# Attention with a routed expert layer: the experts two steps earlier in the last batch, their first row tiles loaded ahead, and the last combine moved behind the last quotient

## The chip, the core and the metric

One Trainium2 chip, one core. The metric is the device time of one execution in microseconds; lower is better. Engines are called by their names in the profile: PE is TensorE, DVE is VectorE, ACT is ScalarE, POOL is GpSimd, SP is SyncE, which here only issues DMAs.

## What is computed

The input is 8 batches of 512 rows of 128 numbers. Each row is normalized, and the result is the input plus an attention layer plus a mixture of experts, both of the normalized row. Everything is float32.

```python
x = L0_attn_x                                    # (8, 512, 128)
xn = _layernorm(x, axis=-1)
x = x + _L0_attn_ref(xn, W_Q, W_K, W_V, W_O) + _L0_ffn_ref(xn, Wg, W1, W2, W3)

# attention: 16 heads of 8, rotary embedding, softmax, output projection
scores = jnp.einsum('bhqd,bhkd->bhqk', q, k) / math.sqrt(HEAD_DIM)
ctx = jnp.einsum('bhqk,bhkd->bhqd', jax.nn.softmax(scores, axis=-1), v)
jnp.einsum('bld,ed->ble', ctx.transpose(0, 2, 1, 3).reshape(B, L, D_MODEL), W_O)

# experts: 8 of them, hidden width 352, the best two of each row with their weights
w, idx = jax.lax.top_k(jax.nn.softmax(xt @ Wg.T, axis=-1), 2)
w = w / (w.sum(axis=-1, keepdims=True) + 1e-20)
h = silu(einsum('td,ehd->teh', xt, W1)) * einsum('td,ehd->teh', xt, W3)
y = sum over the two chosen experts of w * (h @ W2.T)
```

## The kernel before

**Steps.** The order of the work is written out by hand. Every engine runs the same `pipeline` (L296): batches b from -2 to 7 with 16 steps each, and 5 more steps behind the last batch, here called (8, 0) to (8, 4). A step of the attention handles one group of 4 heads (g = s // 4) and one block of 128 keys (kb = s % 4): TensorE makes 4 score matmuls (L584), ScalarE 4 exponentials (L753), and TensorE multiplies the probabilities of the step before with the values (L619, in two halves). The maxima that the softmax subtracts are found two groups ahead: 4 more matmuls for a step (L597) and two reductions on VectorE (L990), each of 1024 columns. There are no maxima left to find from step (7, 8) on, and from there a step uses four banks for scores (`wide`).

**Shared uses.** One bank (7) serves the small work in turn, in the order of the list `USES`, each waiting until the one before has emptied the bank (`misc_emptied`). Of the last batch these are: maxT at steps 1, 5 and 9 (TensorE transposes the maxima, ScalarE copies them to `mrow`, L726, and SyncE sends them with four small DMAs, L419, to the query stack, where the scores of the group that begins three steps later read them), ctxT at steps 2, 6, 10, 14 and (8, 2) (TensorE transposes a finished context, L503, VectorE divides it: reciprocal L953 and quotient L955), ctxnT at step 3 and (8, 3) (transposes, L507, and a copy on ScalarE, L728), and the output projection at step 4 and (8, 4) (L510), whose result VectorE adds to `x_sb` (L963). A batch's last context, ctxnT and output fall into the steps 2 to 4 of the next batch.

**Routing.** From batch 3 on VectorE works out for every row its two experts and a slot. GpSimd then scatters the normalized rows to `slots` in DRAM, ordered by expert, 64 indirect DMAs of 128 rows (L1312); by the table `SENDS` the last of them is issued in step (7, 2). The semaphore `second_sent` counts the second half of them.

**Experts.** Behind step (7, `EXPERTS_AT`) every engine leaves the steps and runs the 71 row tiles of the experts: SyncE loads a tile of 128 rows (L467, four buffers), TensorE transposes it (L668), multiplies it with the two first matrices of its expert (L673, 12 matmuls, whose weights ScalarE has copied to a fixed place, L830), ScalarE applies silu (L844), VectorE multiplies (L1169), TensorE applies the last matrix (L685), VectorE copies the result (L1162), and GpSimd scatters it to `results` in DRAM (L1335). Each tile's work is interleaved with its neighbours'. TensorE waits before it for the bank's uses up to that step, for the probabilities and for the maxima.

**Results.** At the steps `RESULTS_AT` and at step 9 SyncE loads the results of two batches each (`load_results`, "results 0" to "results 3", four of 1 MB); it waits first until the last scatter has landed. GpSimd adds those of batch 0 (L1325, L1329) and VectorE those of batches 1 to 7 (`combine`, L1142, eight instructions for a batch, one batch a step at steps 9 to 15). SyncE stores a batch when it is combined; the last batch is stored behind its output add, which waits for all combines.

Of the kernel before, what the change touches and what calls it, by code (L numbers as in the profile page):

```python
# [31 lines left out]
P = 128  # L32
B, L, D = 8, 512, 128
H, HD = 16, 8
NT = L // P
TILES = B * NT
# [4 lines left out]
STEPS = GROUPS * NT  # L41
# [20 lines left out]
DVE_COMBINES = [c for c in range(B) if c not in POOL_COMBINES]  # L62
# [22 lines left out]
                SENDS[(_b, _s)] = range(_n, _n + _m)  # L85
                _n += _m
assert _n == 2 * TILES
EXPERTS_AT = 5
RESULTS_AT = (6, 8)


def active(b, use):
# [35 lines left out]
def block_kernel(nc, x, w_q, w_k, w_v, w_o, w_g, w1, w2, w3, cos_t, sin_t, ones_rows, out):  # L128
    with ExitStack() as ctx:
        def sb(name, shape, dt=F32):  # L130
            return ctx.enter_context(nc.sbuf_tensor(name, shape, dt))

        def sem(name):
            return ctx.enter_context(nc.semaphore(name))
# [71 lines left out]
        xt = [sb(f"xt{i}", [P, ROW]) for i in range(4)]  # L206
# [15 lines left out]
        slots = nc.dram_tensor("slots", (SLOT_TILES * P, ROW), F32).ap()  # L222
# [28 lines left out]
        first_sent, second_sent, dest_moved = [sem("first_sent0"), sem("first_sent1")], sem("second_sent"), sem("dest_moved")  # L251
        xt_loaded = [sem(f"xt_loaded{i}") for i in range(4)]
# [14 lines left out]
        def wait(eng, semaphore, value):  # L267


            if not isinstance(value, int):  # L270
                value = eng.to_reg(value)
                eng.wait_ge(x_first, 16)
            eng.wait_ge(semaphore, value)
# [22 lines left out]
        def pipeline(eng, step, experts):  # L296


            for b in range(-2, B):
                for s in range(STEPS):  # L300
                    step(b, s, 0)
                    if (b, s) == (B - 1, EXPERTS_AT):
                        experts()
# [24 lines left out]
        def _(sp):  # L328
# [59 lines left out]
            def step(b, s, d):  # L388

                if s == 0 and -1 <= b < B - 1 and b != 0:  # L390
                    write_parts(b + 1, d)
                if s == 2 and -1 <= b < B - 1 and b != 0:
                    load_stacks(b + 1, d)
                if (b, s) == (-1, 14):
                    write_parts(1, 0)
                if (b, s) == (0, 2):
                    load_stacks(1, 0)
                if (b, s) == (-1, 3) or s == 7 and 0 <= b < B - 2:
                    turn_pairs(0, b + 2)
                if (b, s) == (-1, 3) or s == 11 and 0 <= b < B - 2:  # L400
                    turn_pairs(1, b + 2)
                if s == 7 and 0 <= b + 1 < E:
                    load_expert(b + 1, d)
                if s == 6 and 0 <= b < 4:

                    wait(sp, consts, CONSTANTS)
                    quarter = SLOT_TILES // 4
                    for i in range(0, quarter, BLANKS):
                        first = at((quarter * b + i) * P, quarter * P, d)
                        sp.dma_start(slots[bass.ds(first, BLANKS * P)].rearrange("(t p) n -> p t n", p=P),  # L410
                                     blank[:]).then_inc(slots_blank, 16)
                for u in USES:
                    if u[0] == s and u[2] == "maxT" and active(b, u):
                        grp, n = GROUPS * b + u[3], use_no(b, "maxT", u[3], d)
                        wait(sp, misc_emptied, n + 1)
                        pb = (b + u[3] // GROUPS) % 2
                        for j in range(G):
                            first = HALF * (j % 2) + ROWS
                            sp.dma_start(q_st[pb][first:first + MTERMS, 2 * (u[3] % GROUPS) + j // 2, :],  # L419
                                         mrow[MTERMS * j:MTERMS * (j + 1), :]).then_inc(max_rows, 16)  # L420

                if (b, s) == (B - 1, RESULTS_AT[0]):
                    load_results(range(0, 1))
                if (b, s) == (B - 1, RESULTS_AT[1]):
                    load_results(range(1, 2))
                if (b, s) == (B - 1, 9):
                    load_results(range(2, 4))
                if (b, s) == (B - 1, 12):
                    store_batches()
# [21 lines left out]
            def store_batches():  # L451

                for c in range(B - 1):
# [3 lines left out]
                        sp.wait_ge(combined, DVE_COMBINES.index(c) + 1)  # L457
                    sp.dma_start(out_dram[c], x_sb[:, NT * c:NT * (c + 1), :]).then_inc(stored, 16)

            def experts():  # L460
                wait(sp, second_sent, 16 * TILES)

                def tile(j, d):

                    if not peeled(j, d, 4):
                        wait(sp, xT_copied, d + (j - 3))
                    sp.dma_start(xt[j % 4][:], slots[bass.ds((d + j) * P, P), :]).then_inc(  # L467
                        xt_loaded[j % 4], 16)

                expert_loop(sp, tile)  # L470

# [8 lines left out]
        def _(pe):  # L480
# [164 lines left out]
            def experts():  # L645
# [3 lines left out]
                pe.wait_ge(misc_emptied, 1 + max(ORDER[(B - 1,) + u[2:]] for u in USES  # L649
                                                 if active(B - 1, u) and u[0] <= EXPERTS_AT))  # L650
                pe.wait_ge(probs_made, 4 * (STEPS * (B - 1) + EXPERTS_AT + 1))
                pe.wait_ge(max_found, 2 * min(STEPS * B, STEPS * (B - 1) + EXPERTS_AT + 1 + 2 * NT))

# [61 lines left out]
        def _(act):  # L715
# [101 lines left out]
            def experts():  # L817
# [15 lines left out]

                act.wait_ge(pv_done, STEPS * (B - 1) + EXPERTS_AT)
                for j in (0, 1, 2):
# [22 lines left out]
        def _(dve):  # L858
# [122 lines left out]
            def step(b, s, d):  # L981
                g, kb = s // NT, s % NT
                grp = GROUPS * b + g + 2

                def reduce(half):

                    pr, qb = divmod(2 * kb + half, NT)
                    m = 2 * (NT * grp + kb) + half
                    dve.wait_ge(max_scores, at(m + 1, 2 * STEPS, d))
                    nc.vector.tensor_reduce(negm[:, g % 2, qb, 2 * pr:2 * pr + 2],  # L990
                                            ps_m[:, 2 * half:2 * half + 2, :], axis=AX.X, op=ALU.max,
                                            negate=True).then_inc(max_found, 1)

                if 0 <= grp < GROUPS * B:
                    if kb == 0 and grp >= 2:
                        dve.wait_ge(max_split, at(grp - 1, GROUPS, d))
                    reduce(0)
                if (b, s) == (-2, 0):
                    layer_norm(-2, 0)
                if 6 <= s < 10 and 0 <= b + 1 < B - LATE - 2 and b >= 0:  # L1000
                    layer_norm(b + 1, d, (s - 6,))
                if (b, s) == (-1, 14):
                    layer_norm(0, d)
                if (b, s) == (-2, 6):
                    layer_norm(-1, 0)
                if (b, s) == (-1, 6):
                    dve.wait_ge(x_rest, 16 * (B - 3))
                    statistics(2)
                    nc.vector.tensor_scalar(neg_mean[:], mv[:, TILES - LATE * NT:, 0], -1.0, None,
                                            ALU.mult).then_inc(means_known, 1)  # L1010
                for u in uses(b, s, "A"):
                    shared(b, u, d)
                if 0 <= grp < GROUPS * B:
                    reduce(1)
                if (b, s) == (-1, 7):
                    statistics(3)
                if (b, s) == (0, 1):
                    norms(3)
                r = STEPS * (b - ROUTE) + s
                if r == 5:  # L1020
                    shift_logits()
                if r == 7:
                    scores()
                if 8 <= r < 14:
                    choose((r - 8) // 3, (r - 8) % 3)
                for u in uses(b, s, "B"):
                    shared(b, u, d)
                if ROUTED_AT - 8 < r <= ROUTED_AT:
                    find_slots(r - ROUTED_AT + 7)
                if r == ROUTED_AT + 4:  # L1030
                    weigh()
                i = STEPS * (b - B + 1) + s - 2 * NT - 1
                if 0 <= i < len(DVE_COMBINES):
                    combine(DVE_COMBINES[i])


            chain = [0]
# [98 lines left out]
            def combine(c):  # L1136
                dve.wait_ge(y_loaded[c // 2], 32)

                for k in (0, 1):
                    for t in range(NT):  # L1140
                        x_t = x_sb[:, NT * c + t, :]
                        last = nc.vector.scalar_tensor_tensor(x_t, result(c, k)[:, t], r_w[:, k, NT * c + t:NT * c + t + 1],  # L1142
                                                              x_t, op0=ALU.mult, op1=ALU.add)
                    if k == 0:
                        then(last)
                last.then_inc(combined, 1)
# [232 lines left out]
```

## Time and profile before

| | us |
|---|---|
| median of 3 runs | 626.87 (622.89 to 627.27) |
| the profiled execution | 624.26 |
| its span, first to last instruction | 622.3 |
| TensorE busy | 559.3 (90%) |
| VectorE busy | 480.7 (77%) |
| ScalarE busy | 418.4 (67%) |
| GpSimd busy | 251.5 (40%) |
| mean granted TensorE clock | 0.952 |

The shares are means over very different stretches: up to about 425 us attention steps, where VectorE is the busiest beside TensorE; from 430 to 584 us the experts, where TensorE works without a gap; then the last ten attention steps with the combines, and the end. The rows further below are from the places where one stretch passes into the next. A time in them is counted from the span's start.

### The profile page before, as it was taken

The numbers are of one execution on the slowest core, as the hardware profiler recorded it, in microseconds if no ns is written. First come the engines' busy times: TensorE is split into PE (matmuls) and PEld (weight loads), VectorE is DVE, ScalarE is ACT, GpSimd is POOL, SyncE is SP. The second block draws the span as 40 slices with busy tenths as digits, with TensorE's granted clock in tenths as the row PEclk, the third lists the DMA queues.
The fourth block names the chain that finished last, engine by engine and source line by source line (L and its number), as shares of the span: only waits on it lengthen the run. The fifth ranks groups of instructions, "written<-read, shape, count | busy, mean of one in ns | idle before, by whom it ended". The sixth has DMA issues, their size and how long they took to land.

```text
span 622.3 us, 14512 instructions
## 1 busy us (share of the span) xinstructions
PE 559.3 (90%) x4931; PEld 298.2 (48%) x4932; DVE 480.7 (77%) x872; ACT 418.4 (67%) x792; POOL 251.5 (40%) x400
## 2 busy tenths in 40 slices
PE   4468999999999998999999999996999999999984
PEld 2223333333333332232333333334999999999522
DVE  6987899799799789999988999984445454544585
ACT  1323878777787775578777888885566666656692
POOL 4234035025106203312775787760344444444330
PEclk9755999999999999799999999998999999999997
DMA  6564554762671672352175258111222222222384
GB/s 193 142 129 104 105 131 99 124 131 64 136 150 25 153 140 56 80 123 62 36 179 113 70 142 180 51 45 26 57 64 60 64 63 63 64 63 57 89 205 140
DMA packets 66733, 61.88 MB, mean 99 GB/s; under 512 B 7996, under 2 KB 60732, under 8 KB 65324
## 3 DMA queue, kind: packets, MB, share of 16 engines
q1 hardware_dynamic: 62360, 52.30, 37.0%
q0 software_dynamic: 4320, 8.89, 4.9%
q8 instruction: 32, 0.52, 0.4%
q14 instruction: 21, 0.17, 0.1%
HBM read 28.78 MB, written 28.32 MB: 92 GB/s over the span
## 4 chain that ended last, share of the span: by engine, by line
PE 62%; DVE 14%; ACT 13%; issue 5%; DMA 3%; SPq 2%; POOL 1%; ACTq 0%; POOLq 0%; DVEq 0%
PE ps L673 15%; PE ps L584 13%; PE ps L619 12%; ACT probs L753 10%; PE ps L685 8%; DVE negm L990 6%; PE ps L503 2%; PE ps L597 2%; PE ps L527 2%; PE ps L531 2%; DVE x_sb L1142 1%; PE ps L510 1%; PE ps L668 1%; ACT ctx_sb L809 1%; PE ps L498 1%
## 5 line engine op out<-in xcount | busy, mean ns | idle before, releaser
L753 ACT ACTIVATE probs<-ps 128x512 f32<-128x512 f32 x512 | 280.3, 598 | 86.6 <-PE ps L584 80.4
L990 DVE TENSOR_REDUCE negm<-ps 128x2 f32<-128x1024 f32 x256 | 307.1, 1221 | 33.2 <-PE ps L597 26.0
L597 PE MATMUL ps<-k_st,q_st 48*128 48x512 bf16 x512 | 171.4, 405 | 11.6 <-DVE negm L990 11.6
L584 PE MATMUL ps<-q_st,k_st 51*128 51x512 bf16 x512 | 173.9, 390 | 5.4 <-ACT probs L753 0.7
L619 PE MATMUL ps<-probs,v_st 128*32 128x256 f32 x2048 | 165.1, 394 | 9.5 <-ACT ctx_sb L809 4.3
L673 PE MATMUL ps<-xn,probs 128*118 128x128 f32 x852 | 107.2, 276 | 0.0
L1335 POOL DMA_INDIRECT results<-v_stage,y_to x71 | 68.1, 959 | 96.5 <-DVE v_stage L1162 94.2
L673 PEld LDWEIGHTS ps<-xn,probs 128*118 128x118 f32 x852 | 100.9, 186 | 0.0
L584 PEld LDWEIGHTS ps<-q_st,k_st 51*128 51x128 bf16 x512 | 40.3, 93 | 124.9 <-ACT probs L753 90.1
L1169 DVE TENSOR_TENSOR parts<-rest,ps 118x384 f32<-118x384 f32 x71 | 39.4, 555 | 77.9 <-PE ps L673 70.0
L619 PEld LDWEIGHTS ps<-probs,v_st 128*32 128x32 f32 x2048 | 41.2, 108 | 90.0 <-issue 82.5
L1312 POOL DMA_INDIRECT slots<-rows,slot x64 | 62.2, 972 | 20.8 <-issue 15.1
L1255 POOL CAST msplit<-negm 128x16 bf16<-128x16 f32 x32 | 6.8, 214 | 153.3 <-DVE negm L990 153.3
L830 ACT COPY probs<-w_sb 128x704 f32 x71 | 55.2, 779 | 19.2 <-PE ps L673 18.6
L844 ACT ACTIVATE rest<-ps 118x384 f32<-118x384 f32 x71 | 34.9, 491 | 44.8 <-PE ps L673 44.8
L685 PE MATMUL ps<-w_sb,parts 117*128 (+1 forms) x426 | 59.2, 275 | 0.6 <-DVE v_stage L1162 0.6
L685 PEld LDWEIGHTS ps<-w_sb,parts 117*128 117x128 f32 (+1 forms) x426 | 53.1, 191 | 0.8 <-issue 0.8
L597 PEld LDWEIGHTS ps<-k_st,q_st 48*128 48x128 bf16 x512 | 39.0, 94 | 19.1 <-DVE negm L990 17.1
L1285 POOL TENSOR_TENSOR rope_a<-rope_a,rest 128x512 f32<-128x512 f32 x14 | 17.8, 1270 | 45.4 <-DMA rest<-rope_b 41.8
L726 ACT COPY mrow<-ps 12x512 bf16<-12x512 bf16 x32 | 17.9, 559 | 11.3 <-PE ps L498 11.3
L668 PE MATMUL ps<-ident,xt 128*128 128x128 f32 x71 | 19.9, 280 | 5.9 <-DMA xt<-slots 5.4
L503 PE MATMUL ps<-ident,ctx_sb 128*128 128x128 f32 x128 | 21.0, 286 | 0.8 <-ACT ctx_sb L809 0.8
(154 smaller groups left out, 459.5 us busy)
## 6 DMA issues: line engine op xcount, KB each, us to landing
terms<-parts SPq DMA_DIRECT2D x32, 192.0 KB
q_st<-terms SPq DMA_DIRECT2D x14, 384.0 KB, 5.6
k_st<-terms SPq DMA_DIRECT2D x14, 384.0 KB, 9.2
slots<-blank SPq DMA_DIRECT2D x12, 387.0 KB, 5.9
xt<-slots SPq DMA_DIRECT2D x71, 64.5 KB, 1.8
terms<-parts SPq DMA_DIRECT2D x32, 128.0 KB
rest<-rope_b SPq DMA_DIRECT2D x56, 64.0 KB, 2.0
w_sb<-in_w SPq DMA_DIRECT2D x16, 176.0 KB
```

Of the source, the lines that this page charges most:

```text
L584: nc.tensor.matmul(score_bank(b, s, j), k_st[par][own, h // 2, kb * P:(kb + 1) * P], q_st[par][own, h // 2, :], start=True, stop=True).the ...
L597: last = nc.tensor.matmul(ps_m[:, 2 * half + hh, :], q_st[mb][own, 2 * mg + pr, qb * P:(qb + 1) * P], k_st[mb][own, 2 * mg + pr, :], start ...
L619: last = nc.tensor.matmul(ps_ctx[32 * j:32 * j + 32, cols], v_st[pb][:, pk, G * pg + j, :], probs[:, 4 * (ps_ % 2) + j, cols], start=(pk = ...
L673: last = nc.tensor.matmul(ps[0:WIDE, 2 * (j % 2) + k, c * P:(c + 1) * P], w_now[j % 2][:, HID * k + c * STRIDE:HID * k + c * STRIDE + WIDE ...
L685: last = nc.tensor.matmul(ps[:, 5, 0:D], hidT[j % 2][0:m, c * P:(c + 1) * P], w2_sb[0:m, bass.ds(e, 1), c, :].rearrange("p a n -> p (a n)" ...
L753: nc.scalar.activation(probs[:, n % 8, :], score_bank(b, s, j), ACT.Exp, scale=float(HD) ** -0.5).then_inc(probs_made, 1)
L830: nc.scalar.copy(w_now[j % 2].rearrange("p (k n) -> p k n", k=2), w13_sb[:, bass.ds(e, 1), :, :].rearrange("p a k n -> p (a k) n")).then_i ...
L844: nc.scalar.activation(gate[j % 2][0:WIDE], ps[0:WIDE, 2 * (j % 2), 0:CHUNKS * P], ACT.Silu).then_inc(gate_made, 1)
L990: nc.vector.tensor_reduce(negm[:, g % 2, qb, 2 * pr:2 * pr + 2], ps_m[:, 2 * half:2 * half + 2, :], axis=AX.X, op=ALU.max, negate=True).th ...
L1169: nc.vector.tensor_tensor(hidT[j % 2][0:WIDE], gate[j % 2][0:WIDE], ps[0:WIDE, 2 * (j % 2) + 1, 0:CHUNKS * P], ALU.mult).then_inc(hid_made, 1)
L1312: nc.gpsimd.indirect_dma_start(out=slots, out_offset=bass.IndirectOffsetOnAxis(ap=slot[:, k, t:t + 1], axis=0), in_=rows[:, t, :], in_offs ...
L1335: nc.gpsimd.indirect_dma_start(out=results, out_offset=bass.IndirectOffsetOnAxis(ap=y_to[j % UNROLL][:], axis=0), in_=y_sb[j % 4], in_offs ...
```

## The change

The experts stand behind step (7, 3) and not behind (7, 5), so that steps 4 and 5 of the last batch run behind them. SyncE loads the first four row tiles at the end of step (7, 2), where it now waits for the last scatter of rows. Results 0 and 1 are loaded at steps 4 and 6 and not at 6 and 8; results 2 and 3 stay at step 9. VectorE combines batches 1 to 6 at steps 8 to 13, one step earlier than before, and batch 7 at step (8, 3), behind the quotient of the last context, and not at step (7, 15).

```diff
-EXPERTS_AT = 5
-RESULTS_AT = (6, 8)
+EXPERTS_AT = 3
+RESULTS_AT = (4, 6)
...
+                if (b, s) == (B - 1, EXPERTS_AT - 1):
+                    sp.wait_ge(second_sent, 16 * TILES)
+                    for j in range(4):
+                        load_rows(j, 0)
                 if (b, s) == (B - 1, RESULTS_AT[0]):
                     load_results(range(0, 1))
...
+            def load_rows(j, d):
+                sp.dma_start(xt[j % 4][:], slots[bass.ds((d + j) * P, P), :]).then_inc(xt_loaded[j % 4], 16)
+
             def experts():
-                wait(sp, second_sent, 16 * TILES)
 
                 def tile(j, d):
 
                     if not peeled(j, d, 4):
                         wait(sp, xT_copied, d + (j - 3))
-                    sp.dma_start(xt[j % 4][:], slots[bass.ds((d + j) * P, P), :]).then_inc(
-                        xt_loaded[j % 4], 16)
+                        load_rows(j, d)
...
-                i = STEPS * (b - B + 1) + s - 2 * NT - 1
-                if 0 <= i < len(DVE_COMBINES):
+                i = STEPS * (b - B + 1) + s - 2 * NT
+                if 0 <= i < len(DVE_COMBINES) - 1:
                     combine(DVE_COMBINES[i])
+                if (b, s) == (B, 3):
+                    combine(DVE_COMBINES[-1])
```

## Rows read from the trace of the kernel before

**Rows 1.** Chain of waits into the experts: start us, us, what.
```profile
428.51 1.81 DMA xt<-slots
...
431.82 2.56 PE ps L673 x12
434.60 2.47 PE ps L673 x12
...
437.85 1.31 PE ps L673 x12
```
**Rows 2.** Chain of waits in the tail.
```profile
595.27 0.73 SPq L419
598.66 6.22 DMA rope_a<-results
...
616.72 2.09 PE ps L510 x8
```
**Rows 3.** Timeline, TensorE at the entry: start us, us, engine, line, operation [idle before, releaser].
```profile
416.79 0.66 PE L507 MATMUL ps<-ident,ctxn 128*128 128x128 f32 x4
...
417.91 0.64 PE L619 MATMUL ps<-probs,v_st 128*32 128x256 f32 x8
...
419.83 1.16 PE L510 MATMUL ps<-woT,ctxnT 128*128 128x128 f32 x8
...
424.34 0.64 PE L619 MATMUL ps<-probs,v_st 128*32 128x256 f32 x8
430.37 0.48 PE L668 MATMUL ps<-ident,xt 128*128 128x128 f32 x1 [5.39 <-DMA xt<-slots]
...
439.00 0.27 PE L668 MATMUL ps<-ident,xt 128*128 128x128 f32 x1
```
**Rows 4.** Timeline, other engines: last scatters of rows and of results, ctxnT copy.
```profile
416.08 0.96 POOL L1312 DMA_INDIRECT slots<-rows,slot  x1 [0.30 <-issue]
...
418.77 0.59 ACT L728 COPY ctxnT<-ps 128x512 f32<-128x512 f32 x1
...
584.04 0.96 POOL L1335 DMA_INDIRECT results<-v_stage,y_to  x1 [0.55 <-DVE v_stage L1162]
...
586.39 0.38 SPq L449 DMA_DIRECT2D y_first<-results  x1
```
**Rows 5.** Busy time by stretch: stretch, length, PE, PEld, DVE, ACT, POOL, PEclk, DMA, GB/s.
```profile
245.00:250.00 5.00, 3.44 (x27) 0.83 (x27) 4.93 (x7) 3.39 (x6) 1.05 (x4) 0.91 0.23 52
...
417.75:418.00 0.25, 0.25 (x8) 0.09 (x8) 0.00 (x0) 0.20 (x1) 0.00 (x0) 1.00 0.13 33
...
418.60:425.00 6.40, 6.13 (x60) 2.53 (x60) 5.47 (x6) 5.09 (x11) 0.86 (x4) 1.00 0.00 0
425.00:430.40 5.40, 0.03 (x1) 0.04 (x1) 0.70 (x1) 3.49 (x5) 0.00 (x0) 0.97 0.09 25
430.40:434.30 3.90, 3.37 (x15) 3.10 (x16) 0.70 (x4) 0.49 (x1) 0.00 (x0) 0.50 0.28 70
...
612.00:614.90 2.90, 0.00 (x0) 0.00 (x0) 2.81 (x11) 0.00 (x0) 0.00 (x0) 0.91 0.33 94
```
**Rows 6.** Timeline, VectorE and TensorE in the tail.
```profile
604.91 1.14 DVE L1142 SCALAR_TENSOR_TENSOR x_sb<-y_first,r_w,x_sb 128x128 f32<-128x128 f32 x4 [1.66 <-DMA rope_a<-results]
...
609.36 0.25 DVE L953 RECIPROCAL ctx_r<-ps 128x16 f32<-128x16 f32 x1
...
609.86 1.13 DVE L1142 SCALAR_TENSOR_TENSOR x_sb<-y_first,r_w,x_sb 128x128 f32<-128x128 f32 x4
...
614.30 0.25 DVE L953 RECIPROCAL ctx_r<-ps 128x16 f32<-128x16 f32 x1
...
611.26 0.63 PE L503 MATMUL ps<-ident,ctx_sb 128*128 128x128 f32 x4 [0.80 <-ACT ctx_sb L809]
614.93 1.11 PE L507 MATMUL ps<-ident,ctxn 128*128 128x128 f32 x4 [3.04 <-DVE ctxn L955]
```
**Rows 7.** Who waited for whom, behind the experts: us in total, times, longest.
```profile
PEld ps L584 <- DMA q_st<-mrow: 0.6, 1, 0.6
```

## The prediction

> **What bounds the kernel now.** I read four views, in this order. The page first: TensorE is busy 90% of the span, so only stretches where it stands still, or runs at its lower clock, can give much. Then the chain of waits, at the two places where the change cuts in. At the way into the experts [rows 1] it leaves TensorE: behind step 5 of the last batch it runs through SyncE, which sends four maxima DMAs, and then through the load of the first row tile (1.81 us from 428.51), and only then into the expert matmuls. Those four DMAs and what they wait for fill the time from 424.98 (below) to 428.51. The reader is to see too that the first two groups of 12 expert matmuls take 2.56 and 2.47 us and the later ones 1.31. In the tail [rows 2] it goes through SyncE's maxima DMAs of step 9, through the load of the third pair of results (6.22 us), through VectorE's combines and into the last projection, whose eight matmuls take 2.09 us.
>
> Third, the timeline at both places. At the entry [rows 3] TensorE ends step 3 at 417.91 + 0.64 = 418.55 and step 5 at 424.34 + 0.64 = 424.98, and its first expert transposition starts at 430.37 behind 5.39 us of waiting. At the end [rows 6] the last context's transposes are done at 611.26 + 0.63 = 611.89, but VectorE first finishes the combines of batches 6 and 7 and starts the quotient at 614.30; TensorE goes on at 614.93, after 3.04 us. Fourth, the busy time by stretch, for the clock [rows 5]: after the first gap it stands at 0.50, the 1.2 GHz level, where it was 1.00 before; through the second it falls too (mean 0.91). The 0.66 and 1.16 us of the same output transposes and projection at full clock [rows 3] became 1.11 [rows 6] and 2.09 [rows 2].
>
> **Part 1: experts behind step 3, first tiles loaded a step ahead.** Steps 4 and 5 are not removed: they move behind the experts, with all their scores, maxima, output add and maxima DMAs. In the flow they take 424.98 - 418.55 = 6.43 us on TensorE [rows 3], and I put the same 6.43 us behind the experts. What changes in price is the wait.
>
> When can the experts start? ScalarE's ctxnT copy of step 3, which empties the bank that they share, ends at 418.77 + 0.59 = 419.36 [rows 4]. The row tiles need the last scatter of rows: it is issued at 416.08 [rows 4], its packets end by 418.0 [rows 5]. SyncE, whose step 1 DMAs are out long before, is let go at about 418.4 (a scatter of the same kind, at 584.04, let SyncE go on at 586.39, 2.35 us later [rows 4]; 416.08 + 2.35 = 418.43). Plus 1.81 us to land [rows 1]: 420.25. So TensorE waits 420.25 - 418.55 = 1.70 us in place of 5.39: **-3.7 us**. The best end is 419.36 (-4.6). The worst is that the first load lands 2 us later, about one landing more (-1.7). I take 420.25, as each of its terms is a row of the same kind of DMA.
>
> The clock: TensorE works until 418.55 without a break, and then stands still for 1.7 us, not 5.39. If the clock stays up, the first two groups take 1.31 us each: (2.56 - 1.31) + (2.47 - 1.31) = 2.4, and the three transpositions ahead about 0.1 to 0.2 each (0.48 in [rows 3] where the later ones take 0.27): **-2.7 us**. Bounds: 0 if the clock falls as today; -2.7 if not. I take the second, since in [rows 5] the mean clock from 425.00 to 430.40 is 0.97: it held nearly to the end of a wait three times as long.
>
> Restart: the engines come to step 4 empty, as they now come to step 6. In these steps VectorE is busy 5.47 of 6.40 us [rows 5]; if all its gaps were paid a second time this would cost 0.93, if none nothing. I take **+0.3**, as step 4 alone has an output projection (1.16 us) that the next scores stand behind.
>
> The other moved things: SyncE's load of results 0 now stands at step 4, behind the same wait for the last scatter, which ends as far behind the experts as now; results 1 at step 6. Both land before batch 1's combine at step 8 and batch 2's at step 9. ScalarE's weight copies for the first two experts and its table load follow step 3 as they follow step 5 today. I cost them at nothing: TensorE's 1.7 us of waiting and the first two groups of matmuls (2 x 1.31) cover them, and if they were longer, the excess would be added to the start.
>
> **Part 2: combines a step earlier, the last one behind the last quotient.** A combine takes (609.36 - 604.91) / 2 = 2.23 us, and from a quotient's start to TensorE's next work are 614.93 - 614.30 = 0.63 [rows 6]. Moving combines one step up would help if VectorE were late; but the third begins to wait for results 2 and 3, which SyncE still loads at step 9, behind the step's maxima DMAs (595.27, then 598.66 + 6.22 [rows 2]). So in today's times batch 4 still starts at 604.91. New is the order: batches 4, 5 and 6 stand before the quotient of the third context, which was behind 4 and 5 alone: 604.91 + 3 x 2.23 = 611.60, with its quotient 612.23, and only then is the shared bank free for the last transposes (0.63), 612.86; with the last quotient 613.5. Today TensorE goes on at 614.93: **-1.4 us**, not the whole 2.4 that VectorE was late. Results 3 must be there at 609.4; today batch 6 finds them without a wait at 609.86 [rows 6], so this can cost 0.5 at most. The last combine then takes 613.4 to 615.6, under the transposes, the copy (0.6) and the projection, which at full clock end at 613.5 + 0.66 + 0.65 + 1.16 = 616.0. Cover 0.4 us; without it the add would be that much later. Bounds: 0 if results 2 and 3 come 1.4 us later than today, -2.4 if the shared bank did not bind.
>
> The tail's clock: TensorE's wait of 3.04 us shrinks to two of about 1.7 and 0.6 around the transposes. If the clock holds, (1.11 - 0.66) + (2.09 - 1.16) = 1.4 us; if not, 0. The waits of the stretch before are long too, so I take half: **-0.7**.
>
> **Sum.** -3.7 - 2.7 + 0.3 - 1.4 - 0.7 = -8.2 us. The profiled execution took 624.26 (span 622.3): 616.1. It is below the median of the runs, 626.87; the four times shown (622.89, 624.26, 626.87, 627.27) have a mean of 625.3, so I name **617.0 us**, 1.3% less. About 1% (6.3 us) is what a measurement here can tell from no change.
>
> **Rivals.**
> *The clock falls at the experts' start all the same* (0.20). For it: just before 250 us it fell with TensorE busy 3.44 of 5 us [rows 5], so no wait as long as 5 us is needed; and the first transpositions behind the wait are thin work as well. Against: the clock held through most of 5.4 us at 425. Price: the 2.7 us are lost, 617.1 + 2.7 = 619.8, 0.9% less. The Trainium skill ("TensorE: Matmul & The Clock Gate", section "What's actually happening") says that the clock gate's watch runs freely and is not reset by the kernel; by that rule this rival would come true in some executions and not in others, between 617.1 and 619.8.
>
> *The tail gains nothing* (0.15): SyncE gets to results 2 and 3 later, counted from the last steps, than today, and VectorE ends as late as now; then -1.4 and -0.7 go: 619.2. For it: these loads set VectorE's start at 604.91 today, with 1.66 us of waiting [rows 6]. Against: nothing ahead of them in SyncE's queue behind step 6 is new.
>
> *The early loads do not come early* (0.05): the last scatter is released late and the gap stays near 5.4 us; 617.1 + 3.7 = 620.8, and the change only moves work.
>
> *Slower* (0.04): step 5's maxima DMAs now stand on SyncE behind the wait for the last scatter and behind 1 MB of results, and step 8's first score waits for them. For it: today TensorE already waits 0.6 us for step 9's maxima rows [rows 7]. Against: results 0 are issued 2.35 us behind the last scatter and land about 6.2 us on (as results 2 in [rows 2]), as steps 4 and 5 end (6.4 us); the four DMAs then need 4 x 0.73 us to issue, and steps 6 and 7 lie between. It decides only when the rows land over 8.2 us too late: at 10 us 627, at 15 us 632.
>
> *More gain* (0.04): start at 419.36 (0.9 more), the full clock in the tail (0.7), and a bank that does not bind (1.0): 617.1 - 2.6 = 614.5.
>
> **How the numbers follow.** Forecast 0.52, rivals 0.20, 0.15, 0.05, 0.04, 0.04. Range 613 to 622: at the low end the larger gain on the lower base (622.89 - 8.2 - 1.7 = 613.0), at the high end the clock rival on the median as base (626.87 - 8.2 + 2.7 = 621.4), rounded up for what of the other two lies near 620; some 0.15 is left out. Faster by over 1%: nine tenths of the forecast, a third of the first two rivals and the last: 0.47 + 0.12 + 0.04, some 0.64. Slower by over 1%: 0.04. Within 1%: 0.32.
>
> **What would show it.** In the changed kernel: the first expert transposition about 1.7 us behind step 3's last values (5.4: part 1 fails); expert groups of 1.31 us from the first on, clock 1.00 (2.5 us: the clock rival); about 6.7 us from step 4's first score to step 6's; VectorE idle before batch 4 for longer than today's 1.66 us; the last combine between the last quotient and the last add; the projection at 1.16 or 2.09 us. A wait of step 8's first score on maxima rows would make the forecast wrong, and so would a last quotient that still waits for a combine of batch 7.

## The result, and the profile after

| | before | changed |
|---|---|---|
| median of 14 runs | 626.89 us (622.36 to 629.92) | 619.16 us (617.12 to 622.76) |
| ratio, 95% interval | | 0.9896 (0.9872 to 0.9919) |
| the profiled execution | 624.26 us | 619.60 us |
| its span | 622.3 us | 617.7 us |
| TensorE busy | 559.3 us | 557.1 us |

The changed kernel is faster by 7.7 us in the medians, and by 0.8 to 1.3% by the interval. Line numbers moved a little: scores are now L589, values L624, last contexts' transposes L508, ctxnT L512, output L515, expert transposition L673, first expert matmuls L678, combines L1149, quotients L958 and L960, maxima DMAs still L419, row loads L465.

At the entry of the experts, the timeline of the changed kernel (start, length, engine, line, operation, [idle before, releaser]), as in [rows 3] and [rows 4]:

```profile
417.31 0.95 POOL L1319 DMA_INDIRECT slots<-rows,slot  x1 [0.30 <-issue]
...
419.59 11.18 SPq L465 DMA_DIRECT2D xt<-slots  x9
...
420.55 0.64 PE L624 MATMUL ps<-probs,v_st 128*32 128x256 f32 x8
422.76 0.30 PE L673 MATMUL ps<-ident,xt 128*128 128x128 f32 x1 [1.57 <-ACT ctxnT L733]
...
423.74 1.53 PE L678 MATMUL ps<-xn,probs 128*118 128x128 f32 x12
...
425.21 1.47 PE L678 MATMUL ps<-xn,probs 128*118 128x128 f32 x12
```

TensorE waits 1.57 us where it waited 5.39 [rows 3], and its releaser is no longer the load of the rows but ScalarE's copy of ctxnT. The first two expert groups take 1.53 and 1.47 us. The same view of the kernel before has for them:

```profile
431.62 2.77 PE L673 MATMUL ps<-xn,probs 128*118 128x128 f32 x12
...
434.39 2.68 PE L673 MATMUL ps<-xn,probs 128*118 128x128 f32 x12
```

The timeline counts the overlap of neighbours in each, so its figures are above those of the chain of waits: its 2.77 and 2.68 us are the 2.56 and 2.47 of [rows 1], and its 1.48 for the third group is the chain's 1.31. The chain of waits of the changed kernel (start, length, what) shows what the 1.57 us are made of:

```profile
421.33 0.48 ACTq L828
421.82 0.19 ACT ctxnT L733
422.01 0.75 issue
422.76 0.31 PE ps L673
```

The copy ends at 422.01, and for 0.75 us more, up to the first transposition, TensorE waits for nothing that the profile shows. The row load, issued at 419.59, would by the 1.81 us of [rows 1] have landed at 421.40 (an estimate; the row loads of this stretch took 1.9 to 2.1 us to land, which makes it 421.7 at the latest).

Behind the first two groups something else is late. The timeline of ScalarE, VectorE and TensorE:

```profile
424.04 1.28 ACT L849 ACT_TABLE_LOAD   x1
...
425.85 0.55 DVE L1176 TENSOR_TENSOR parts<-rest,ps 118x384 f32<-118x384 f32 x1 [1.56 <-ACT rest L849]
...
426.39 0.28 DVE L1163 COPY xn<-ps 128x128 f32<-128x128 f32 x1
...
427.80 1.48 PE L678 MATMUL ps<-xn,probs 128*118 128x128 f32 x12
```

ScalarE loads its table behind the first weight copies, VectorE waits 1.56 us for the first silu behind that, and VectorE's copy of the third tile's transposition, which TensorE needs to go on, stands behind this wait. The third group starts 427.80 - 422.76 = 5.04 us behind the first transposition.

In the tail, the timeline of VectorE and TensorE in the changed kernel, as in [rows 6]:

```profile
601.59 1.14 DVE L1149 SCALAR_TENSOR_TENSOR x_sb<-y_first,r_w,x_sb 128x128 f32<-128x128 f32 x4 [4.24 <-DMA rope_a<-results]
...
607.22 1.14 DVE L1149 SCALAR_TENSOR_TENSOR x_sb<-rope_b,r_w,x_sb 128x128 f32<-128x128 f32 x4
608.27 0.25 DVE L958 RECIPROCAL ctx_r<-ps 128x16 f32<-128x16 f32 x1
...
609.73 0.26 DVE L958 RECIPROCAL ctx_r<-ps 128x16 f32<-128x16 f32 x1 [0.88 <-PE ps L508]
...
610.24 1.13 DVE L1149 SCALAR_TENSOR_TENSOR x_sb<-y_first,r_w,x_sb 128x128 f32<-128x128 f32 x4
611.40 1.14 DVE L1149 SCALAR_TENSOR_TENSOR x_sb<-rope_b,r_w,x_sb 128x128 f32<-128x128 f32 x4
614.27 0.69 DVE L968 TENSOR_TENSOR x_sb<-ps,x_sb 128x512 f32<-128x512 f32 x1 [1.73 <-PE ps L515]
...
605.92 1.07 PE L624 MATMUL ps<-probs,v_st 128*32 128x256 f32 x16 [0.60 <-ACT probs L758]
608.91 0.79 PE L508 MATMUL ps<-ident,ctx_sb 128*128 128x128 f32 x4 [1.92 <-DVE ctxn L960]
610.37 1.12 PE L512 MATMUL ps<-ident,ctxn 128*128 128x128 f32 x4 [0.68 <-DVE ctxn L960]
612.16 2.07 PE L515 MATMUL ps<-woT,ctxnT 128*128 128x128 f32 x8 [0.67 <-ACT ctxnT L733]
```

VectorE's wait for results 2 grew from 1.66 to 4.24 us. The third quotient (608.27) stands behind batch 6's combine, so the last transposes wait 1.92 us for the bank. The last combine runs from 610.24 to 612.54, under ctxnT's transposes, their copy and the first 0.4 us of the projection, and the last add waits for TensorE alone. ctxnT and output are as slow as before. The busy time by stretch (stretch, length, PE, PEld, DVE, ACT, POOL, clock, DMA, GB/s) shows the clock behind that: 1.00 over the first two expert groups and through the wait of 1.92 us, a mean of 0.63 from the last transposes to ctxnT, and 0.50, the 1.2 GHz level, from there.

```profile
422.76:427.80 5.04, 4.37 (x35) 3.94 (x36) 2.34 (x10) 4.80 (x7) 0.00 (x0) 1.00 0.14 30
606.99:608.91 1.92, 0.00 (x1) 0.01 (x1) 1.79 (x7) 0.59 (x1) 0.00 (x0) 1.00 0.82 247
608.91:610.37 1.46, 0.79 (x4) 0.41 (x4) 0.60 (x3) 0.00 (x0) 0.00 (x0) 0.63 0.62 183
610.37:612.16 1.79, 1.12 (x4) 0.72 (x4) 1.75 (x7) 0.58 (x1) 0.00 (x0) 0.50 0.00 0
```

To compare kernels whose runs scatter by some us, I cut each profile at TensorE's instructions: (a) last values before the experts to the first expert transposition, (b) from there to the first score behind the experts, (c) from there to the last values, (d) from there to the end of the span. Kernels with the experts behind step 5 have steps 4 and 5 ahead of (a); for them 6.43 us [rows 3] are added to the sum (the two steps take 6.42 in e2, e3, e5 and e9).

| kernel | a | b | c | d | sum | median less that of before on the same chip |
|---|---|---|---|---|---|---|
| before | 5.39 | 153.45 | 26.64 | 11.84 | 203.75 | |
| changed | 1.57 | 151.16 | 33.07 | 10.71 | 196.51 | -7.7 |
| e1, loads at the experts | 1.57 | 152.42 | 33.07 | 10.22 | 197.28 | -5.3 |
| e2, loads ahead alone | 1.54 | 151.24 | 26.65 | 11.62 | 197.48 | -5.3 |
| e3, order of combines alone | 5.34 | 153.32 | 26.64 | 9.80 | 201.53 | -1.5 |
| e4, results 2 and 3 at step 8 | 1.58 | 151.99 | 35.00 | 8.06 | 196.63 | -4.3 |
| e5, before, kept warm | 5.58 | 150.86 | 26.65 | 11.05 | 200.57 | -2.8 |
| e6, results 1 and 2 at step 6 | 1.61 | 152.07 | 33.08 | 8.00 | 194.76 | -8.4 |
| e7, e6 with the tail kept warm | 1.75 | 152.45 | 33.07 | 8.08 | 195.35 | -9.5 |
| e8, all together | 0.98 | 151.75 | 33.07 | 8.08 | 193.88 | -10.4 |
| e9, without the move | 1.53 | 152.28 | 26.65 | 10.49 | 197.38 | -7.0 |
| e10, the changed kernel again | 1.57 | 152.11 | 33.07 | 10.64 | 197.39 | -6.7 |

By this table the profiled change is worth 203.75 - 196.51 = 7.24 us: 3.82 in (a), 2.29 in (b), nothing in (c), as 33.07 - 26.64 is 6.43, and 1.13 in (d). The spans differ by 4.6 only, because step 3 ended at 421.19 in the one execution and at 418.55 in the other. Ahead of that only SyncE's four row loads are new; in e1's profile, whose code has them at the experts, step 3 ended at 424.42, and in that of e10, the changed kernel again, at 422.41. The sums leave this stretch out and the medians hold it: for the seven kernels with the move the medians' gain is on average 0.31 us below that of the sums, for the four without it 0.36, so the stretch ahead favours neither.

All that differs in (b) lies in its first tiles: from the third group's start on it takes 146.1 to 146.3 us in all twelve profiles. Up to that start it takes 7.32 us in the kernel before, 5.04 in the changed one and 5.90 in e10.

### The profile page after: what moved, and what is told of

The parts are those of the page before. It is cut to its first block, busy times and chain, and to the rows that moved or that the text cites. A ratio compares the mean times of both kernels' runs of the same rounds, so it can differ in the third digit from the quotient of the medians.

```text
span 617.7 us, 14511 instructions
## 1 busy us (share of the span) xinstructions
PE 557.1 (90%) x4931; PEld 295.9 (48%) x4932; DVE 480.5 (78%) x872; ACT 418.2 (68%) x792; POOL 251.0 (41%) x400
## 4 chain that ended last, share of the span: by engine, by line
PE 62%; DVE 15%; ACT 13%; issue 5%; DMA 3%; SPq 1%; ACTq 0%
PE ps L678 15%; PE ps L589 13%; PE ps L624 13%; ACT probs L758 10%; PE ps L690 8%; DVE negm L995 7%; PE ps L602 2%; PE ps L508 2%; PE ps L515 1%; PE ps L536 1%; PE ps L673 1%; PE ps L532 1%; ACT ctx_sb L814 1%; PE ps L503 1%; DVE x_sb L1149 1%
## 5 line engine op out<-in xcount | busy, mean ns | idle before, releaser
L589 PE MATMUL ps<-q_st,k_st 51*128 51x512 bf16 x512 | 174.0, 390 | 7.3 <-DMA q_st<-mrow 2.0
L624 PE MATMUL ps<-probs,v_st 128*32 128x256 f32 x2048 | 165.8, 396 | 9.6 <-ACT ctx_sb L814 4.3
L678 PE MATMUL ps<-xn,probs 128*118 128x128 f32 x852 | 104.8, 273 | 0.0
L589 PEld LDWEIGHTS ps<-q_st,k_st 51*128 51x128 bf16 x512 | 40.4, 94 | 126.8 <-ACT probs L758 86.3
L678 PEld LDWEIGHTS ps<-xn,probs 128*118 128x118 f32 x852 | 98.4, 182 | 0.0
L624 PEld LDWEIGHTS ps<-probs,v_st 128*32 128x32 f32 x2048 | 41.3, 108 | 90.7 <-issue 83.1
L508 PE MATMUL ps<-ident,ctx_sb 128*128 128x128 f32 x128 | 21.6, 292 | 1.9 <-DVE ctxn L960 1.9
L673 PE MATMUL ps<-ident,xt 128*128 128x128 f32 x71 | 19.4, 274 | 2.2 <-ACT ctxnT L733 1.6
```

The costliest lines, as they stand in the source:

```text
L589: nc.tensor.matmul(score_bank(b, s, j), k_st[par][own, h // 2, kb * P:(kb + 1) * P], q_st[par][own, h // 2, :], start=True, stop=True).the ...
L624: last = nc.tensor.matmul(ps_ctx[32 * j:32 * j + 32, cols], v_st[pb][:, pk, G * pg + j, :], probs[:, 4 * (ps_ % 2) + j, cols], start=(pk = ...
L678: last = nc.tensor.matmul(ps[0:WIDE, 2 * (j % 2) + k, c * P:(c + 1) * P], w_now[j % 2][:, HID * k + c * STRIDE:HID * k + c * STRIDE + WIDE ...
```

## The experiments

**e1, the early load undone.**

```diff
-                if (b, s) == (B - 1, EXPERTS_AT - 1):
-                    sp.wait_ge(second_sent, 16 * TILES)
-                    for j in range(4):
-                        load_rows(j, 0)
...
             def experts():
+                wait(sp, second_sent, 16 * TILES)
...
-                        load_rows(j, d)
+                    load_rows(j, d)
```

> The changed kernel with the load of the first four row tiles (and the wait for the last scatter) put back to the head of the experts. Theory: on SyncE nothing stands between the end of step 2 and the experts behind step 3, so the order of its DMAs is the same and the early load is an early load in name only: TensorE waits again about 1.6 us between the last values and the first expert transposition, ratio to the kernel before 0.990 as with the full change. Rival: loading a step ahead is what shortens the wait; then it goes back towards 5 us, the first expert groups take 2.5 us again, and the ratio is 0.995 to 1.0.

Measured: ratio 0.9915 (0.9883 to 0.9948), the wait 1.57 us. The timeline of TensorE and SyncE:

```profile
422.81 5.07 SPq L461 DMA_DIRECT2D xt<-slots  x6
...
425.99 0.30 PE L670 MATMUL ps<-ident,xt 128*128 128x128 f32 x1 [1.57 <-ACT ctxnT L730]
...
426.96 2.09 PE L675 MATMUL ps<-xn,probs 128*118 128x128 f32 x12
...
429.06 2.52 PE L675 MATMUL ps<-xn,probs 128*118 128x128 f32 x12
```

SyncE loads the rows 3.2 us ahead of the first transposition, as in the changed kernel (419.59 and 422.76), though the code has the load at the experts. The theory holds: behind step 3 the early load changes no order on SyncE. What the theory did not expect is the pair of slow groups: with the same wait of 1.57 us the clock fell here.

**e2, the early load without the move.** The kernel before with `load_rows` at the end of step 4, `EXPERTS_AT` 5, `RESULTS_AT` and combines as they were.

```diff
 EXPERTS_AT = 5
...
+                if (b, s) == (B - 1, EXPERTS_AT - 1):
+                    sp.wait_ge(second_sent, 16 * TILES)
+                    for j in range(4):
+                        load_rows(j, 0)
...
```

The lines left out are `load_rows` itself and the wait taken from the head of the experts, as in the change.

> The kernel before with one thing changed: the first four row tiles are loaded at the end of step 4, ahead of the DMAs of step 5's maxima; the experts stay behind step 5, results and combines stay. Theory: what kept TensorE waiting at the entry is SyncE's order alone (four maxima DMAs, then the load). The wait falls from 5.4 to about 1.5 us, the first two expert groups run at the full clock (1.3 us in place of 2.5), the tail stays as before: -3.8 - 2.4 = about -6 us, ratio 0.990. Rival: the move of the experts by two steps is what pays; then this kernel gains under 2 us, ratio 0.997 or more.

Measured: ratio 0.993 (0.9905 to 0.9954), 5.3 us in the medians. The timeline of SyncE and TensorE:

```profile
421.29 1.77 SPq L465 DMA_DIRECT2D xt<-slots  x4
429.75 2.74 SPq L419 DMA_DIRECT2D q_st<-mrow  x4
...
430.49 0.30 PE L673 MATMUL ps<-ident,xt 128*128 128x128 f32 x1 [1.53 <-ACT mrow L731]
...
431.46 1.53 PE L678 MATMUL ps<-xn,probs 128*118 128x128 f32 x12
...
432.94 1.47 PE L678 MATMUL ps<-xn,probs 128*118 128x128 f32 x12
```

The maxima DMAs of step 5 now stand behind the loads, and TensorE's wait is 1.53 us with the experts where they were. So the entry's whole gain is to be had by SyncE's order alone; the move gets it because step 3 has no maxima DMAs ahead of the experts.

**e3, the order of the combines alone.** The kernel before with the last hunk of the change.

```diff
-                i = STEPS * (b - B + 1) + s - 2 * NT - 1
-                if 0 <= i < len(DVE_COMBINES):
+                i = STEPS * (b - B + 1) + s - 2 * NT
+                if 0 <= i < len(DVE_COMBINES) - 1:
                     combine(DVE_COMBINES[i])
+                if (b, s) == (B, 3):
+                    combine(DVE_COMBINES[-1])
```

> The kernel before with the other thing changed: batches 1 to 6 combined a step earlier, batch 7 behind the last quotient; experts and loads as before. Theory: VectorE's last combine leaves the path: from the last values (last L619) to the last context's output transposes (L507) 3.4 us in place of 4.5, the entry as before, -1.1 us, ratio 0.998. Rival: without two more steps to cover the loads of the results VectorE gets to the third context's quotient no earlier, and the tail gains nothing: 4.5 us, ratio 1.0.

Measured: ratio 0.998 (0.9949 to 1.0011), which the time alone cannot tell from no change. The timeline of TensorE in the tail, where the last values end at 611.90:

```profile
613.52 0.66 PE L503 MATMUL ps<-ident,ctx_sb 128*128 128x128 f32 x4 [1.62 <-DVE ctxn L955]
614.86 0.66 PE L507 MATMUL ps<-ident,ctxn 128*128 128x128 f32 x4 [0.68 <-DVE ctxn L955]
616.19 2.08 PE L510 MATMUL ps<-woT,ctxnT 128*128 128x128 f32 x8 [0.68 <-ACT ctxnT L728]
```

ctxnT's transposes start 614.86 - 611.90 = 2.96 us behind the last values, against 4.47 before. So the new order gains about 1.5 us by itself, without the two steps behind the experts; here ctxnT was still at the full clock (0.66) and the output was not. Batch 4 waits 1.31 us for results 2 here and starts 5.69 us ahead of the last values, in the changed kernel 5.40.

**e4, results 2 and 3 at step 8.** The changed kernel, with one number changed.

```diff
-                if (b, s) == (B - 1, 9):
+                if (b, s) == (B - 1, 8):
                     load_results(range(2, 4))
```

> The changed kernel with results 2 and 3 loaded at step 8, ahead of the DMAs of step 9's maxima, and not behind them at step 9. Theory: the tail of the changed kernel is bound by these loads (VectorE waits 4.24 us for them before batch 4). With them early VectorE waits under 1 us in all, the third quotient is done in time, and the last transposes follow the last context's copy: 0.8 us behind the last values and not 1.9, so -1.1 us against the changed kernel, ratio 0.988. Rival: 2 MB of results now stand ahead of step 9's maxima DMAs, step 12's first score waits for them, and the gain is lost: 1 to 3 us slower than the changed kernel, ratio 0.992 to 0.995.

Measured: ratio 0.9936 (0.9905 to 0.9966), no better than the changed kernel. Who waited for whom behind the experts (us in total, times, longest):

```profile
DVE ctx_r L958 <- PE ps L508: 5.8, 2, 5.5
...
PEld ps L589 <- DMA q_st<-mrow: 2.6, 1, 2.6
```

The theory's mechanism came, and so did the rival's loss. VectorE no longer waits for results, only for TensorE, and (d) falls to 8.06 us. But step 12's first score waits 2.6 us for the maxima rows, which came behind 2 MB of results (0.5 in the changed kernel), and (c) grows by 1.93.

**e5, the kernel before, kept warm.**

```diff
                 load_expert(0, 0)
+                for i in range(28):
+                    nc.tensor.transpose(ps[:, 4, 0:P], ident[:], ident[:])
                 turn(0, 0)
```

> The kernel before with 28 transposes of the identity on TensorE, into a bank that is free, in the wait ahead of the first expert transposition (about 4 us of the 5.4; their result is not used). Theory: the first two expert groups take 2.77 and 2.68 us in the kernel before because the clock fell in that wait, and for no other cause; kept busy, TensorE runs them in 1.5 us each (as the trace shows pairs overlapped), from the first transposition to the first score behind the experts 151.2 us and not 153.4, ratio 0.996. Rival: the first tiles are slow by themselves (weights, first use); then 2.5 to 2.8 us each stay, 153.4 us, ratio 1.0.

Measured: ratio 0.9965 (0.9933 to 0.9996). The timeline of TensorE:

```profile
426.90 3.25 PE L706 MATMUL ps<-ident 128*128 128x128 f32 x28 [1.54 <-ACT mrow L728]
430.94 0.33 PE L668 MATMUL ps<-ident,xt 128*128 128x128 f32 x1 [0.80 <-DMA xt<-slots]
...
431.94 1.53 PE L673 MATMUL ps<-xn,probs 128*118 128x128 f32 x12
...
433.42 1.47 PE L673 MATMUL ps<-xn,probs 128*118 128x128 f32 x12
```

The rows are as late as before, yet the first groups take 1.53 and 1.47 us and (b) falls by 153.45 - 150.86 = 2.6 us. The third group starts 4.59 us behind the first transposition and not 7.32, so the fallen clock cost the kernel before 2.73 us: its first tiles are not slow by themselves. ScalarE has loaded its table by 429.49 here, ahead of the first transposition, and nothing of it is left to wait for.

**e6, results 1 and 2 at step 6.** The changed kernel, with results 2 in a time in which the queue stood idle, and results 3 left at step 9.

```diff
                 if (b, s) == (B - 1, RESULTS_AT[1]):
-                    load_results(range(1, 2))
+                    load_results(range(1, 3))
                 if (b, s) == (B - 1, 9):
-                    load_results(range(2, 4))
+                    load_results(range(3, 4))
```

> The changed kernel with results 1 and 2 loaded at step 6 and results 3 at step 9: results 2 use the time in which the queue stands idle between steps 6 and 9 and are through before step 9's maxima DMAs. Theory: VectorE finds batch 4 ready (the wait of 4.24 us goes), the third quotient is not late, the last transposes start 0.8 us behind the last values in place of 1.92, the maxima rows of step 9 are not held up, from the first score to the last values 33.1 us; -1.1 to -2.5 us against the changed kernel, the larger figure if the clock holds. Rival: results 2 still hold up step 12's first score as with all results at step 8 (35.0 us), nothing gained.

Measured: 616.93 us, ratio 0.9868 (0.9846 to 0.9890). The timeline of TensorE in the tail:

```profile
609.60 0.63 PE L508 MATMUL ps<-ident,ctx_sb 128*128 128x128 f32 x4 [0.80 <-ACT ctx_sb L814]
610.90 0.66 PE L512 MATMUL ps<-ident,ctxn 128*128 128x128 f32 x4 [0.68 <-DVE ctxn L960]
612.23 1.16 PE L515 MATMUL ps<-woT,ctxnT 128*128 128x128 f32 x8 [0.68 <-ACT ctxnT L733]
```

The last transposes now follow the copy of the context and no longer VectorE, the clock holds through the shorter waits, (d) is 8.00 us, and (c) is unchanged at 33.08.

**e7, the tail kept warm besides.** e6 with 5, 4 and 4 transposes of the identity in steps (8, 1), (8, 2) and (8, 3).

> The kernel with results 1 and 2 at step 6, and 13 transposes of the identity on TensorE in its waits behind the last values, around the last context's transposes (their result is not used). Theory: the last two groups, ctxnT and output, are slow in the changed kernel (1.12 and 2.07 us) because the clock falls in these waits; kept busy they take 0.66 and 1.16, from the last values to the end 8.1 us. Rival: the transposes stand in the way of the work and cost what they save: 9 us or more.

Measured: 615.82 us, ratio 0.9848 (0.9823 to 0.9873); (d) is 8.08 us. This tells nothing of the clock: e6 shows the same 0.66 and 1.16 us without it. The extra transposes cost nothing and gained nothing.

**e8, all together.** e7, with this ahead of the waits at the head of TensorE's experts:

```diff
...
+                load_expert(0, 0)
+                pe.wait_ge(max_found, 2 * (STEPS * (B - 1) + EXPERTS_AT + 1 + 2 * NT) - 1)
+                for i in range(6):
+                    nc.tensor.transpose(ps[:, 2, 0:P], ident[:], ident[:])
...
-                load_expert(0, 0)
                 turn(0, 0)
```

> The kernel of results 1 and 2 at step 6 with the 13 transposes in the tail, and at the experts' start the register load of the first expert's number ahead of the waits and 6 transposes of the identity in the wait. Theory: of the changed kernel's 1.57 us at the entry 0.75 are TensorE's own issue behind the last wait, most of it this register load; moved ahead, the wait falls to about 1.0 us, and the clock no longer falls in it (expert groups 1.5 us); with the tail at about 8 us behind the last values some 4 us faster than the changed kernel, ratio 0.985. Rival: the issue time stays (other instructions), and the time is that of the tail alone, ratio 0.988.

Measured: 614.94 us, ratio 0.9838 (0.9815 to 0.9861), the fastest of all; the interval lies below the changed kernel's in its first measurement (0.9872 to 0.9919) and just overlaps that of e10 below (0.9853 to 0.9903). The timeline of TensorE at the entry, where the last values end at 422.12:

```profile
422.05 0.87 PE L665 MATMUL ps<-ident 128*128 128x128 f32 x6
423.10 0.30 PE L681 MATMUL ps<-ident,xt 128*128 128x128 f32 x1 [0.17 <-ACT ctxnT L740]
...
424.41 1.54 PE L686 MATMUL ps<-xn,probs 128*118 128x128 f32 x12 [0.18 <-ACT probs L842]
```

The transposition starts 0.17 us behind the copy and no longer 0.75, so most of that time went to what the edit moved. That this is the register load is argued and not shown by itself, as the edit also puts a wait and six transposes there. The wait (a) is 0.98 us and the first two groups took 1.54 and 1.47 us: the clock held, as it did without transposes in the changed kernel's first profile. Part of it is given back at once: the first group now waits for ScalarE's weight copy, VectorE 2.16 us for the silu behind the table load, the third group starts 5.63 us behind the first transposition, and (b) is 151.75, not 151.16.

**e9 and e10, the changed kernel without the move, and as it is.** e9 has `EXPERTS_AT` 5 and `RESULTS_AT` (6, 8), all else as changed.

```diff
-EXPERTS_AT = 3
-RESULTS_AT = (4, 6)
+EXPERTS_AT = 5
+RESULTS_AT = (6, 8)
```

> The changed kernel with the experts back behind step 5 and results 0 and 1 back at steps 6 and 8: the early load of the rows (now at the end of step 4) and the new order of the combines without the move of steps 4 and 5. Theory: the two edits carry the whole gain and the move itself adds nothing to it: wait at the entry about 1.6 us, from the last values to the end 9.8 to 10.7 us, ratio 0.989 to 0.991, the same as the changed kernel on this chip within 0.3%. Rival: the two steps behind the experts are what gives the loads of the results their time; then this kernel loses 1.5 us or more to the changed one.

> The changed kernel once more, as the neighbour of the run without the move on the same chip: ratio 0.990, wait at the entry 1.6 us, from the last values to the end 10.2 to 10.7 us. By the reading that the clock falls at the entry in some executions, the first two expert groups take either 1.5 us each or one of them up to 2.7.

Measured on one chip: e9 618.85 us, ratio 0.9911 (0.9877 to 0.9944); e10 619.21 us, ratio 0.9878 (0.9853 to 0.9903). The medians differ by 0.4 us, the sums of the table by 0.01; the intervals overlap, and so widely that a gain by the move of up to about 0.75% (an estimate: the ratios differ by 0.33%, and their half intervals are 0.34 and 0.25%) is not excluded. In the profiles the move by itself adds nothing. TensorE's timeline in e10:

```profile
423.98 0.30 PE L673 MATMUL ps<-ident,xt 128*128 128x128 f32 x1 [1.57 <-ACT ctxnT L733]
...
425.05 2.77 PE L678 MATMUL ps<-xn,probs 128*118 128x128 f32 x12
...
427.77 1.47 PE L678 MATMUL ps<-xn,probs 128*118 128x128 f32 x12
```

This is the very same kernel as the changed one, with the same wait of 1.57 us, and here its first group took 2.77 us. The busy time by stretch has a granted clock of 0.57 over it:

```profile
424.00:426.00 2.00, 1.46 (x7) 1.30 (x8) 0.70 (x4) 1.98 (x3) 0.00 (x0) 0.57 0.12 29
```

## Why the prediction was right, and where it was not

The time of 619.16 us lies inside 613 to 622, 2.2 us above the 617.0 named; the gain of 7.7 us in the medians (6.5 by the ratio) stands against 8.2 forecast. Step by step:

- *The wait, -3.7.* Measured -3.82. The size was right, the reason not: the forecast let the rows be the last to come, with ctxnT's copy 0.9 us ahead of them. In the run step 3 ended 2.6 us later while the last scatter was issued only 1.2 us later, so the rows were there first, and the wait is the copy (0.82 us behind the last values) and the 0.75 us behind it, which the forecast did not have. That two wrong parts make up the right size is luck. It also took the early load for a part of the gain; by e1 it is none behind step 3, and by e2 it would have been all of it behind step 5.
- *The clock at the entry, -2.7.* The price was right: e5 measures 2.73 for the fallen clock. But ScalarE's weight copies and table load, put at nothing as covered by the wait and the first two groups, took back 5.04 - 4.59 = 0.45 us, which leaves -2.29 in the changed kernel's profile. And its rival was given too small a chance: of the eight profiles with a wait of 1.5 to 1.8 us here, the clock held only in that one and in e2's (151.2 in (b)); in e1, e4, e6, e7, e9 and e10 it fell, with 152.0 to 152.5. So the rival given 0.20 is the usual case. It costs about 1 us (152.0 to 152.5 against 151.2) and not the 2.7 it was priced at, as the low stretch here ended sooner: in e10 the second group took 1.47 us again, in the kernel before 2.68. The changed kernel's usual gain here is then nearer to 1.5 (the mean of (b) in its two profiles and in e1's is 151.9, against 153.45 before). The Trainium skill's rule ("TensorE: Matmul & The Clock Gate", "What's actually happening"), that the clock gate's watch runs freely, fits the traces: the same kernel held the clock in one execution (1.53 us for the first group) and lost it in another (2.77).
- *Restart, +0.3.* Measured 0: 33.07 - 26.64 = 6.43, the very time of the two steps in the flow.
- *The order of the combines, -1.4.* Measured 4.47 - 3.38 = -1.09 in the profile; -1.13 by the end of the span. The mechanism went as told: batch 4 waits longer for results 2 (4.24 us), the third quotient stands behind one combine more, the last combine is covered. The last transposes ran partly at the lower clock (0.79 us). The order alone was worth 1.51 (e3); with the move results 2 came 0.3 us later, counted from the last values, and ctxnT started 3.31 to 3.38 us behind them (changed, e1, e10) and not 2.96 or 3.13 (e3, e9).
- *The tail's clock, -0.7.* Measured 0: ctxnT 1.12 and output 2.07 us in the changed kernel and in e10. It is not the same in every execution: in e1, with a first wait of 1.97 us, ctxnT took 0.66 and only the output was slow (2.08). In e4 and e6, where the waits were 0.80, 0.68 and 0.68 us, both were fast.
- *The base.* The forecast put 625.3 under its sum; the 14 runs' median is 626.89. That is 1.6 of the 2.2 us by which the time lies above the forecast.

Of the rivals, the tail that gains nothing and the early loads that are not early did not come ((d) fell by 1.13 us, (a) by 3.82), and the larger gain did not either. The late maxima rows did not come in the changed kernel: step 8's first score did not wait for them, and step 12's waited 0.5 us as before (0.6, [rows 7]). e4 shows the mechanism is real: with 2 MB ahead of them the rows of step 9 were 2.6 us late.

## What to carry to other kernels

When an engine waits for a load, look first at what stands ahead of that load in the queue that issues it: four small DMAs that nobody needed for some steps cost 3.8 us of waiting and up to 2.7 of clock (e5), and putting the load ahead of them (e2) gained at the entry what moving the work gained. A load brought forward can be in the way in turn, so put it where the queue stands idle (e6) and not merely early (e4). And a gain that depends on the clock holding through a wait is to be counted at a part of its size until some executions have shown it.

## What was not expected of the hardware

- The clock fell behind waits of TensorE of only about 1.6 us in six of eight profiles, though in [rows 5] it held through most of 5.4 us. It held with 28 transposes in the long wait (e5) and with six in the short one (e8); one profile each, and in the short wait it held twice without them, so e8 does not show that the six were needed.
- TensorE spent 0.75 us between the release of its last wait and its first transposition; with the register load moved ahead of the waits, and six transposes in them, it was 0.17 us (e8).
- The stretch up to the end of step 3, in which TensorE's work is the same in all kernels, ended at 418.55, 421.19 and 424.42 us in three profiles (before, changed, e1). Differences of 1 to 2 us between kernels were therefore read from the stretches and not from the times.
